# A transformer block on eight cores: the router's spreading products issued in pairs on two quarters of TensorE's rows

## The chip, the cores and the metric

One Trainium2 chip, all eight of its NeuronCores. Each core computes one of the eight sequences of the batch (2048 tokens of 4096 channels); the cores run the same program and exchange nothing. The metric is the device time in microseconds of the slowest core. Below, TensorE is PE (its weight loads are PEld), VectorE is DVE, ScalarE is ACT, GpSimd is POOL and SyncE is SP.

## The reference, cut to what matters

```python
x = x + layernorm(attention(layernorm(x)))          # 32 query heads, 8 key/value heads, causal, rope
# and then, for h = layernorm(x):
routing   = softmax(h @ gate_w.T)                    # 8 numbers for each token
in_scale  = routing @ in_channel_scale               # tokens x 4096
out_scale = routing @ out_channel_scale              # tokens x 4096
out = ((h * in_scale) @ sign(weight).T) * out_scale + bias
x = x + layernorm(out)
```

The two products of the routing have a contraction of 8 only: for each token they blend eight rows of 4096 scales. Each result is as large as the activations themselves.

## The kernel before

The order of the work is written out by hand. `groups` lists the large products: query, key and value groups for tokens 0 to 1023 and then for 1024 to 2047, eight groups "o" (attention's output projection) for either half, and then the eight groups "f" (the sign weights, 512 output channels each) three times: for the token blocks 0 and 1 together, for block 2, and for block 3. A block is 512 tokens. `pass_c` does one group for one block: 128 matmuls of 128x128 by 128x512, in four chunks `c` of the contraction and four token tiles `j`. It yields after every four matmuls. Such a yield is a step, and there are 3584 of them; the groups "f" begin with step 2561.

Everything else is a `Side`: a generator that yields the amount of work done and is advanced after each step, so that its work is spread evenly between two given steps. It only sets the order of the instructions in each engine's queue. The engines take their queues in order, and semaphores hold back what is not ready.

Four sides matter here. `ln23a` (steps 2058 to 2540, beside the groups "o" of the second half) and `ln23b` (2568 to 3050, beside "f" for blocks 0 and 1) each take two blocks through `ln23` (both layer norms of eight token tiles, their transposes to channel-major, the router) and then through `in_scale`. `fin0` (3092 to 3404, beside "f" for block 2) normalizes blocks 0 and 1 and writes them out. `fin2` (3350 to 3500) and the end of the last pass do so for blocks 2 and 3.

The router's weights of a token lie four times in `rt`, in the rows 0 to 7 of each quarter of 32 partitions, zeros filling the rest. `in_scale` makes 32 products for a block, one for each 128 channels `ec`: a weight load of 32 rows of `ics` and a 512-column matmul into one of the two banks `RB` (`next_s` takes them by turns), and then a DVE multiplication of the block's channels by that bank. Quarter `ec // 8` of `ics` is used for eight products, then the next. One product is issued at a time, about one a step. `out_scale` makes one such product for a token tile and 512 output channels, in chunk 2 of `pass_c` just ahead of the tile's eight matmuls; all products of a group use quarter `i // 2` of `ocs`; ACT casts the bank to `osb`, and after chunk 3 `evac_f` multiplies by it on DVE, adds the bias (`bia`, loaded through SP's queue for each group) and takes the statistics: three DVE operations a tile.

The two banks `RB` serve also the transposes of `ln23` (four a tile, each emptied by one ACT copy to `blk`), the router's logits (`gate`), and the transpose of its result to `rt`. Large matmuls use the other six banks.

POOL's queue issues the weight loads (`wsg` from the signs in `wfs`, two groups ahead, each waiting for PE to be done with the buffer) and, in blocks 2 and 3, the reloads of `x2s` (`tail_fetch`), some of which wait for output stores. SP's queue issues the loads and stores of the sides and the bias. `ocs` is loaded once, after attention.

Of the kernel before, what the change touches and what calls it, by code (L numbers as in the profile page):

```python
# [6 lines left out]
F32 = mybir.dt.float32  # L7
BF16 = mybir.dt.bfloat16
FP8 = mybir.dt.float8e4
AF = mybir.ActivationFunctionType  # L10
ALU = mybir.AluOpType
# [16 lines left out]
def f_mm(out, lhsT, rhs, start=True, stop=True):  # L28
    return lambda e: e.matmul(out, lhsT, rhs, start=start, stop=stop)  # L29
# [18 lines left out]
def f_acopy(out, in_):  # L48
    return lambda e: e.copy(out, in_)  # L49


def f_tt(out, a, b, op):
    return lambda e: e.tensor_tensor(out, a, b, op=op)  # L53
# [38 lines left out]
class Prog:  # L92
# [44 lines left out]
    def pe(self, make, waits=(), sig=False):  # L137
        return self.put("tensor", make, waits, "sT" if sig else None, 1)

    def act(self, make, waits=()):  # L140
        return self.put("scalar", make, waits, "sA", 1)

    def dve(self, make, waits=()):
        return self.put("vector", make, waits, "sV", 1)

    def load(self, eng, out, in_, name, waits=()):
        return self.put(eng, f_dma(out, in_), waits, name, 16)
# [49 lines left out]
def build_program():  # L197
    nc = bass.Bass("TRN2", target_bir_lowering=False)
    dt_in = lambda n, s, t: nc.dram_tensor(n, s, t, kind="ExternalInput").ap()
# [6 lines left out]
    wffn = dt_in("wffn", [8, 4, 128, 4096], F32)  # L206
    gate_in = dt_in("gate_in", [128, 256], F32)
    ics_in = dt_in("ics_in", [128, 1024], F32)
    ocs_in = dt_in("ocs_in", [128, 1024], F32)
    bias_in = dt_in("bias_in", [1, E], F32)  # L210
    ident_in = dt_in("ident_in", [128, 128], BF16)
    tri_in = dt_in("tri_in", [128, 128], BF16)
# [12 lines left out]
    K = 1024  # L225
    BASE = 16512
    R0, R1, R2 = BASE, BASE + 32 * K, BASE + 64 * K
# [8 lines left out]
    al = nc.alloc_sbuf_tensor_at  # L236
# [22 lines left out]
    x5 = al("x5", [128, E], F32, offset=R1)  # L259
    o5 = al("o5", [128, E], BF16, offset=R1 + 16 * K)  # L260
    ics = al("ics", [128, 1024], BF16, offset=R1 + 24 * K)
    ocs = al("ocs", [128, 1024], BF16, offset=R1 + 26 * K)
    rt = [al(f"rt{i}", [128, 1024], BF16, offset=R1 + (28 + 2 * i) * K) for i in range(2)]

    xfc = [al(f"xfc{i}", [128, 1024], F32, offset=R1 + i * 6 * K) for i in range(4)]
# [5 lines left out]
    o = F0  # L271
# [25 lines left out]
    o = p_end  # L297
# [3 lines left out]
    osb = [small(f"osb{i}", [128, 512], BF16, K) for i in range(4)]  # L301
    bia = small("bia", [128, 512], F32, 2 * K)
    yst = [small(f"yst{i}", [128, 512], BF16, K) for i in range(3)]
    o = p_end + 2048
# [7 lines left out]
    pe, act, dve, load = p.pe, p.act, p.dve, p.load  # L312
# [7 lines left out]
    def next_s():  # L320
        turn["s"] += 1
        return RB[(turn["s"] - 1) % 2]
# [91 lines left out]
    groups = []  # L414
# [7 lines left out]
    F_FIRST = groups.index(("f", 0, (0, 1)))  # L422
# [22 lines left out]
    def at(idx, f):  # L445
        calls.setdefault(idx, []).append(f)
# [138 lines left out]
    def pass_c(g, kind, i, tb, last, c_inner, before=None):  # L585

        x = blk[{"v": XB, "o": AB, "f": FB}[kind][tb]]
        flush_norms()
        bs = [next_m() for _ in range(4)]
        order = [(c, j) for c in range(4) for j in range(4)]  # L590
        if c_inner:
            order = [(c, j) for j in range(4) for c in range(4)]
        for c, j in order:
            b = bs[j]
            if c == 0 and before:
                before(tb * 4 + j)
            if kind == "f" and c == 2:
                out_scale(i, tb, j)
            tk = None
            for q in range(8):  # L600
                ec = c * 8 + q
                w = []
                if q == 0:
                    w = [w_tok[g, c]] + (xt_tile[tb * 4 + j] if kind == "v" else a_tok[kind, tb][c])
                    if c == 0:
                        w = w + b.free
                tk = pe(f_mm(b.f, x[:, ec * 512 + j * 128:ec * 512 + (j + 1) * 128],
                             chunk(g, c)[:, q * 512:(q + 1) * 512], ec == 0, ec == 31), w, sig=(q == 7))
                if q == 7:
                    xuse["x" if kind == "v" else kind, tb] = [tk]  # L610
                if q % 4 == 3:
                    yield 1
            if j == 3 and last:
                w_next(g, c, [tk])
            if c == 3:
                {"v": evac_v, "o": evac_o, "f": evac_f}[kind](i, tb, j, b, tk)
# [59 lines left out]
    r1_over = [[]]  # L676
# [124 lines left out]
    cst = {}  # L801
    rt_tok = {}
    ev3 = {}

    def load_consts():
        cst["g"] = load("gpsimd", gate[:, :], gate_in[:, :], "cg", r1_over[0])
        cst["i"] = load("gpsimd", ics[:, :], ics_in[:, :], "ci", r1_over[0])
        cst["o"] = load("gpsimd", ocs[:, :], ocs_in[:, :], "co", r1_over[0])

    ln23_in = {}  # L810

# [9 lines left out]
    def ln23(t, more):  # L821
        tb, j = t // 4, t % 4
# [46 lines left out]
        tk = None  # L869
        evs = []  # L870
        for c in range(4):
            b = next_s()
            for q in range(8):
                ec = c * 8 + q
# [12 lines left out]
        x = blk[FB[tb]]  # L887
        b = next_s()
        for ec in range(32):
            tk = pe(f_mm(b.f[:, 0:8], x[:, ec * 512 + j * 128:ec * 512 + (j + 1) * 128],  # L890
                         gate[:, ec * 8:(ec + 1) * 8], ec == 0, ec == 31),
                    ([cst["g"], evs[3]] + b.free) if ec == 0 else (), sig=(ec == 31))
        yield 1
        mx = dve(f_max(rsm[:, 8:9], b.f[:, 0:8], negate=True), [tk])
        yield 0.5
        ex = act(f_acc(rsm[:, 0:8], b.f[:, 0:8], AF.Exp, rsm[:, 8:9], 1.0, rsm[:, 9:10]), [mx])
        b.free = [ex]
        yield 1
        rc = dve(f_rcp(rsm[:, 10:11], rsm[:, 9:10]), [ex])
        r4 = rsb[:, :].rearrange("p (a b) -> p a b", b=32)[:, :, 0:8]  # L900
        rb = dve(f_ts(r4, rsm[:, 0:8].unsqueeze(1).broadcast_to([128, 4, 8]), rsm[:, 10:11], 1.0,
# [11 lines left out]
    def in_scale(tb):  # L913
        x = blk[FB[tb]]
        toks = [[] for _ in range(4)]
        to = (tb % 2) * 512
        for ec in range(32):
            b = next_s()
            g, n = ec // 8, ec % 8
            pr = slice(g * 32, g * 32 + 32)  # L920
            tk = pe(f_mm(b.f, ics[pr, n * 128:(n + 1) * 128], rt[tb // 2][pr, to:to + 512]),
                    [cst["i"]] + rt_tok[tb] + b.free, sig=True)
            v = dve(f_tt(x[:, ec * 512:(ec + 1) * 512], x[:, ec * 512:(ec + 1) * 512], b.f, ALU.mult),
                    [tk] + ev3[tb * 4 + 3])
            b.free = [v]
            toks[g] = [v]
            yield 1
        a_tok["f", tb] = toks

    f_over = {0: [], 1: [], 2: [], 3: []}  # L930
# [18 lines left out]
    ystat = {}  # L949
    ybn_free = [[]]  # L950

    def load_bias(i):
        bia_tok[0] = load("sync", bia[:, :], bias_in[0, i * 512:(i + 1) * 512].partition_broadcast(128),
                          "bia", bia_free[0])

    def out_scale(i, tb, j):
        if j == 0 and tb != 1:
            load_bias(i)
        g = i // 2
        pr = slice(g * 32, g * 32 + 32)  # L960
        n = fin["os"] % 4
        fin["os"] += 1
        b = next_s()
        to = (tb % 2) * 512 + j * 128
        tk = pe(f_mm(b.f, rt[tb // 2][pr, to:to + 128], ocs[pr, (i % 2) * 512:(i % 2) * 512 + 512]),
                [cst["o"]] + rt_tok[tb] + b.free, sig=True)
        ev = act(f_acopy(osb[n][:, :], b.f), [tk] + osb_free[n])
        b.free = [ev]
        osb_tok[tb, j] = (n, ev)

    def evac_f(i, tb, j, b, tk):
        t = tb * 4 + j
# [233 lines left out]
    at(2046, more_banks)  # L1206
    at(2056, after_attention)
    at(2561, o2_gone)
    at(2566, after_out)
    at(3080, after_ln3)  # L1210
    at(3332, block2_over)
# [32 lines left out]
def stage_shared(w_in, w_out, w_ffn, gate_w, ics, ocs, bias):  # L1244
    f32 = np.float32
    wt = np.ascontiguousarray(w_in.T)
    wqk = np.empty((40, 128, 4096), f32)
    for fc in range(40):
        blk = wt[:, fc * 128:(fc + 1) * 128].reshape(32, 128, 128)
        wqk[fc] = blk.transpose(1, 0, 2).reshape(128, 4096)  # L1250

    def stage_w(w):
        n = w.shape[0] // 512
        st = np.empty((n, 4, 128, 8 * 512), f32)
        wtt = np.ascontiguousarray(w.T)
        for b in range(n):
            blk = wtt[:, b * 512:(b + 1) * 512].reshape(32, 128, 512)
            for c in range(4):
                st[b, c] = blk[c * 8:(c + 1) * 8].transpose(1, 0, 2).reshape(128, 8 * 512)
        return st  # L1260

    def stage_s(m):
        st = np.zeros((4, 32, 1024), f32)
        st[:, 0:8, :] = m.reshape(8, 4, 1024).transpose(1, 0, 2)
        return st.reshape(128, 1024)

    gate_stg = np.ascontiguousarray(
        gate_w.T.reshape(32, 128, 8).transpose(1, 0, 2).reshape(128, 256)).astype(f32)
    inv = ROPE_BASE ** (-np.arange(0, D, 2, dtype=f32) / D)
    ang = np.arange(S, dtype=f32)[:, None] * inv[None, :].astype(f32)  # L1270
    c = np.cos(ang).astype(f32).T
    s = np.sin(ang).astype(f32).T
    return dict(
        wqk=wqk, wv=stage_w(w_in[5120:6144]), wout=stage_w(w_out), wffn=stage_w(w_ffn),
        gate_in=gate_stg, ics_in=stage_s(ics), ocs_in=stage_s(ocs),
        bias_in=np.ascontiguousarray(bias, f32).reshape(1, E),
        ident_in=np.eye(128, dtype=BF16NP),
        tri_in=np.triu(np.ones((128, 128), f32)).astype(BF16NP),
        cos_in=np.concatenate([c, c], 0).astype(BF16NP),
        sin_in=np.concatenate([s, -s], 0).astype(BF16NP),  # L1280
    )
# [21 lines left out]
```

How the kernel before makes its waits and increments, by code:

```python
        def f(e, make=make, tgt=tgt, pairs=tuple(pairs)):  # L127
            for (h, v) in pairs:
                e.wait_ge(h, v)
            i = make(e)
            if tgt is not None:
                i.then_inc(*tgt)
# [19 lines left out]
    def wait(self, eng, toks):  # L152
        pairs = tuple((self.sem[t[0]][0], t[1]) for t in toks)
        self.q[eng].append(lambda e, pairs=pairs: [e.wait_ge(h, v) for (h, v) in pairs])
```

## Time and profile before

| | |
|---|---|
| median of three runs | 4134.55 us (4120.65 to 4147.13) |
| profiled execution, its own time | 4127.55 us |
| its span, core 6, the slowest | 4126.0 us |
| spans of the eight cores | 4091.9 to 4126.0 us |
| granted TensorE clock, core 6 | 0.978 |
| busy: PE, DVE, ACT, POOL | 94%, 42%, 35%, 4% |
| mean busy share of the DMA engines, 40 slices | 2 to 9 tenths |

The trace is of core 6. Times are microseconds from the span's start. A busy share of PE of 94% says that some matmul was under way nearly all the time, and not that each had the least possible cost: matmuls overlap in the array, and the time from the start of one to the start of the next is what counts. A row of the view in order of time gives the start, the busy time, the engine, the line, the operation with the tiles that it writes and reads, how many were merged into the row, and in brackets the idle time of that engine just before and what ended it.

### The profile page before, as it was taken

What the parts mean: (1) busy time and instruction counts of PE and PEld (TensorE: products, weight loads), DVE (VectorE), ACT (ScalarE), POOL (GpSimd) and SP (SyncE); (2) the same over time, 40 slices, a digit from 0 to 9 for tenths busy, and PEclk for the clock granted to TensorE, in tenths of its full rate; (3) what the DMA queues carried; (4) which work ended last, traced back from release to release, by engine and by line L of the source; (5) the groups of instructions that cost most, each with busy time, mean ns of one, the idle gap of its engine ahead of it and who ended that gap; (6) DMA issues with size and microseconds to landing.
All of it is one profiled execution on the core that took longest, in us unless ns stands there. A gap on an engine that the chain in (4) does not pass through costs nothing.

```text
span 4126.0 us, 61645 instructions; the slowest of 8 cores (4091.9 to 4126.0 us)
## 1 busy us (share of the span) xinstructions
PE 3870.7 (94%) x22113; PEld 1897.1 (46%) x22448; DVE 1722.9 (42%) x3284; ACT 1428.4 (35%) x2293; POOL 171.7 (4%) x327
## 2 busy tenths in 40 slices
PE   5999999988888999999999999989999999999997
PEld 2444444444444454555555555444444434344343
DVE  5155555755544453122211111334345666543444
ACT  2111111144555433366666666222212212121222
POOL 0000000000000000000000000000000000000110
PEclk8999999999999999999999999999999999999999
DMA  9445656588987834633332233885844534267874
GB/s 230 74 86 101 121 101 125 124 163 179 188 165 154 163 65 83 151 75 75 76 70 61 64 70 100 217 186 152 206 110 159 169 106 168 70 196 226 237 252 166
DMA packets 189945, 565.69 MB, mean 137 GB/s; under 512 B 21328, under 2 KB 96208, under 8 KB 160976
## 3 DMA queue, kind: packets, MB, share of 16 engines
q0 software_dynamic: 46512, 269.05, 34.5%
q1 hardware_dynamic: 143136, 292.68, 22.4%
q8 instruction: 187, 3.06, 0.3%
q14 instruction: 110, 0.90, 0.1%
HBM read 620.95 MB, written 142.61 MB: 185 GB/s over the span
## 4 chain that ended last, share of the span: by engine, by line
PE 76%; DMA 12%; DVE 5%; issue 3%; ACT 3%; SPq 1%; DVEq 0%; ACTq 0%; POOL 0%; POOLq 0%
PE ps L29 74%; DMA Qs<-qst 3%; DMA out<-xfc 3%; PE ps L33 2%; ACT pt L37 2%; DMA o<-out2s 2%; DMA wfs<-sgo 1%; DVE bn L77 1%; DMA x<-xin 1%; SPq L89 1%; DMA bia<-bias_in 1%; DMA wsl<-wv 1%; DVE yt L53 1%; DVE yst L53 1%; DVE t L53 0%
## 5 line engine op out<-in xcount | busy, mean ns | idle before, releaser
L29 PE MATMUL ps<-wsl,blk_r 128*128 128x512 bf16 x4982 | 1214.6, 384 | 47.6 <-DMA wsl<-wv 19.9
L29 PE MATMUL ps<-blk_r,wsl 128*128 128x512 bf16 x4986 | 1177.6, 383 | 12.6 <-DVE t L53 5.4
L37 ACT ACTIVATE pt<-ps,qmx 128x512 bf16<-128x512 f32 (+3 forms) x1280 | 763.0, 622 | 650.1 <-PE ps L29 640.3
L29 PEld LDWEIGHTS ps<-blk_r,wsl 128*128 128x128 bf16 x5120 | 494.1, 99 | 561.5 <-issue 24.0
L29 PEld LDWEIGHTS ps<-wsl,blk_r 128*128 128x128 bf16 x5120 | 478.0, 99 | 533.3 <-issue 78.1
L29 PE MATMUL ps<-qb,k_sb 128*128 128x512 bf16 (+3 forms) x1221 | 416.8, 347 | 65.1 <-ACT pt L37 49.0
L29 PE MATMUL ps<-wsg,blk_kv 128*128 128x512 fp8e4 x2048 | 470.6, 380 | 0.0
L29 PE MATMUL ps<-wsg,blk_r 128*128 128x512 fp8e4 x2048 | 457.2, 381 | 10.6 <-DVE yt L53 10.6
L29 PE MATMUL ps<-v_sb,pt 128*128 128x129 bf16 x4352 | 412.3, 222 | 13.1 <-DVE rec L73 5.1
L53 DVE TENSOR_TENSOR pt<-pt,tri 128x128 bf16<-128x128 bf16 x512 | 113.6, 225 | 697.0 <-ACT pt L37 684.8
L29 PEld LDWEIGHTS ps<-v_sb,pt 128*128 128x128 bf16 x4352 | 318.9, 98 | 140.3 <-issue 8.1
L29 PEld LDWEIGHTS ps<-wsg,blk_r 128*128 128x128 bf16 x2048 | 195.8, 98 | 255.0 <-issue 31.0
L29 PEld LDWEIGHTS ps<-wsg,blk_kv 128*128 128x128 bf16 x2048 | 188.5, 98 | 232.1 <-issue 28.8
L49 ACT CAST osb<-ps 128x512 bf16<-128x512 f32 x128 | 74.7, 585 | 466.4 <-PE ps L29 454.5
L53 DVE TENSOR_TENSOR t<-ps,sinb 64x512 f32<-64x512 f32 x320 | 220.5, 689 | 9.9
L29 PEld LDWEIGHTS ps<-qb,k_sb 128*128 128x128 bf16 x1280 | 125.3, 98 | 211.4 <-issue 111.7
L37 ACT ACTIVATE qsq<-qst 128x512 bf16<-128x512 bf16 x128 | 80.1, 625 | 378.8 <-DVE qst L53 377.4
L53 DVE TENSOR_TENSOR t<-ps,cosb 128x512 f32<-128x512 f32 x160 | 110.2, 689 | 238.6 <-PE ps L29 234.4
L77 DVE BATCH_NORM_STATS2 bn<-x 128x6 f32<-128x512 f32 x256 | 162.6, 682 | 57.4 <-DMA x<-xin 51.4
L37 ACT ACTIVATE mv<-mv,epsc 128x1 f32<-128x1 f32 x64 | 19.0, 297 | 414.4 <-DVE mv L81 414.4
L77 DVE BATCH_NORM_STATS2 bn<-o 128x6 f32<-128x512 bf16 x128 | 78.1, 679 | 180.8 <-DMA o<-out2s 180.8
L41 ACT ACTIVATE sgo<-sgw 128x1024 fp8e4<-128x1024 bf16 x128 | 134.1, 1047 | 51.3 <-DMA wfs<-sgo 42.7
(84 smaller groups left out, 2122.4 us busy)
## 6 DMA issues: line engine op xcount, KB each, us to landing
wsl<-wqk POOLq DMA_DIRECT2D x80, 1024.0 KB, 11.2
x<-xin SPq DMA_DIRECT2D x128, 512.0 KB, 8.7
wsl<-wout POOLq DMA_DIRECT2D x64, 1024.0 KB, 9.9
wsg<-wfs POOLq DMA_DIRECT2D x96, 512.0 KB, 5.2
sgw<-wffn POOLq DMA_DIRECT2D x32, 1024.0 KB, 14.1
x2s<-x SPq DMA_DIRECT2D x64, 512.0 KB, 4.0
wsl<-wv POOLq DMA_DIRECT2D x16, 1024.0 KB, 9.7
Qs<-qst SPq DMA_DIRECT2D x128, 128.0 KB, 7.4
```

The lines of the kernel that those rows point to most:

```text
L29: return lambda e: e.matmul(out, lhsT, rhs, start=start, stop=stop)
L33: return lambda e: e.transpose(out, in_, ident)
L37: return lambda e: e.activation(out, in_, func, bias=bias, scale=scale)
L41: return lambda e: e.activation(out, in_, AF.Sign, saturate=False)
L49: return lambda e: e.copy(out, in_)
L53: return lambda e: e.tensor_tensor(out, a, b, op=op)
L77: return lambda e: e.bn_stats(out, in_)
L89: return lambda e: e.dma_start(out=out, in_=in_)
```

## The change

`in_scale` goes through the channels in another order and issues two products together: for each `n` first quarters 0 and 1, then quarters 2 and 3. Both banks of `RB` must be free before the first matmul of a pair; the second alone signals, and the two multiplications wait for it. A pair yields 2 instead of 1 for each product. `out_scale` is called for `j` 0 and 2 only and makes the products of two token tiles, from quarters `j` and `j + 1`; both banks must be free, one signal, two casts. For that the scales of one group must lie in all four quarters, so `ocs` becomes two tiles of 512 columns, and `load_ocs` loads one tile for each group through POOL's queue, one group ahead: 24 loads in place of one. In the router the maximum and the exponential follow the logits without a yield between them, and a single yield of 2.5 stands behind them.

```diff
-            if kind == "f" and c == 2:
-                out_scale(i, tb, j)
+            if kind == "f" and c == 0 and j == 0 and tb != 1 and g + 1 < len(groups):
+                load_ocs(g + 1)
+            if kind == "f" and c == 2 and j % 2 == 0:
+                out_scale(g, i, tb, j)
...
-        cst["o"] = load("gpsimd", ocs[:, :], ocs_in[:, :], "co", r1_over[0])
+        ocs_free[0] = ocs_free[1] = r1_over[0]
...
-        yield 1
         mx = dve(f_max(rsm[:, 8:9], b.f[:, 0:8], negate=True), [tk])
-        yield 0.5
         ex = act(f_acc(rsm[:, 0:8], b.f[:, 0:8], AF.Exp, rsm[:, 8:9], 1.0, rsm[:, 9:10]), [mx])
         b.free = [ex]
-        yield 1
+        yield 2.5
...
-        for ec in range(32):
-            b = next_s()
-            g, n = ec // 8, ec % 8
-            pr = slice(g * 32, g * 32 + 32)
-            tk = pe(f_mm(b.f, ics[pr, n * 128:(n + 1) * 128], rt[tb // 2][pr, to:to + 512]),
-                    [cst["i"]] + rt_tok[tb] + b.free, sig=True)
-            v = dve(f_tt(x[:, ec * 512:(ec + 1) * 512], x[:, ec * 512:(ec + 1) * 512], b.f, ALU.mult),
-                    [tk] + ev3[tb * 4 + 3])
-            b.free = [v]
-            toks[g] = [v]
-            yield 1
+        for n in range(8):
+            for g0 in (0, 2):
+                bs = [next_s(), next_s()]
+                tk = None
+                for g, b in zip((g0, g0 + 1), bs):
+                    pr = slice(g * 32, g * 32 + 32)
+                    tk = pe(f_mm(b.f, ics[pr, n * 128:(n + 1) * 128], rt[tb // 2][pr, to:to + 512]),
+                            [cst["i"]] + rt_tok[tb] + bs[0].free + bs[1].free, sig=(g != g0))
+                for g, b in zip((g0, g0 + 1), bs):
+                    ec = g * 8 + n
+                    v = dve(f_tt(x[:, ec * 512:(ec + 1) * 512], x[:, ec * 512:(ec + 1) * 512], b.f, ALU.mult),
+                            [tk] + ev3[tb * 4 + 3])
+                    b.free = [v]
+                    toks[g] = [v]
+                yield 2
...
+    def load_ocs(g):
+        n = g % 2
+        ocs_tok[n] = load("gpsimd", ocs[n][:, :], ocs_in[groups[g][1]], f"co{n}", ocs_free[n])
...
-        g = i // 2
-        pr = slice(g * 32, g * 32 + 32)
-        n = fin["os"] % 4
-        fin["os"] += 1
-        b = next_s()
-        to = (tb % 2) * 512 + j * 128
-        tk = pe(f_mm(b.f, rt[tb // 2][pr, to:to + 128], ocs[pr, (i % 2) * 512:(i % 2) * 512 + 512]),
-                [cst["o"]] + rt_tok[tb] + b.free, sig=True)
-        ev = act(f_acopy(osb[n][:, :], b.f), [tk] + osb_free[n])
-        b.free = [ev]
-        osb_tok[tb, j] = (n, ev)
+        bs = [next_s(), next_s()]
+        tk = None
+        for n, b in zip((j, j + 1), bs):
+            pr = slice(n * 32, n * 32 + 32)
+            to = (tb % 2) * 512 + n * 128
+            tk = pe(f_mm(b.f, rt[tb // 2][pr, to:to + 128], ocs[g % 2][pr, :]),
+                    [ocs_tok[g % 2]] + rt_tok[tb] + bs[0].free + bs[1].free, sig=(n != j))
+        ocs_free[g % 2] = [tk]
+        for n, b in zip((j, j + 1), bs):
+            k = fin["os"] % 4
+            fin["os"] += 1
+            ev = act(f_acopy(osb[k][:, :], b.f), [tk] + osb_free[k])
+            b.free = [ev]
+            osb_tok[tb, n] = (k, ev)
...
+    at(2548, lambda: load_ocs(F_FIRST))
```

## Rows read from the trace of the kernel before

**Rows 1.** The page's first lines: busy time, share of the span and instructions.

```profile
span 4126.0 us, 61645 instructions; the slowest of 8 cores (4091.9 to 4126.0 us)
PE 3870.7 (94%) x22113; PEld 1897.1 (46%) x22448; DVE 1722.9 (42%) x3284; ACT 1428.4 (35%) x2293; POOL 171.7 (4%) x327
```

**Rows 2.** Waits of PE, 2600 to 4126 us: total us, times, longest us.

```profile
PE ps L33 <- DVE o L57: 22.5, 6, 10.5
PE ps L29 <- DVE yt L53: 10.6, 2, 7.3
PE ps L29 <- DVE blk_r L53: 5.8, 8, 1.5
```

**Rows 3.** Chain of work that ended last, 3560 to 4126 us: start, us, what.

```profile
3759.00 10.00 DMA out<-xfc
...
3883.18 10.86 DMA bia<-bias_in
...
3931.09 165.24 PE ps L29 x735
```

**Rows 4.** Groups by line: busy us, mean ns | idle before and its releaser.

```profile
L29 PE MATMUL ps<-rt,ics 32*128 32x512 bf16 x128 | 49.3, 385 | 5.8 <-DVE blk_r L53 5.8
L29 PE MATMUL ps<-ocs,rt 32*128 32x512 bf16 x128 | 49.1, 384 | 0.0
```

**Rows 5.** In order of time, one cycle of `in_scale` for block 0.

```profile
2809.25 0.39 PE L29 MATMUL ps<-rt,ics 32*128 32x512 bf16 x1
...
2809.57 1.04 PE L29 MATMUL ps<-wsl,blk_r 128*128 128x512 bf16 x4
2809.74 0.69 DVE L53 TENSOR_TENSOR blk_kv<-blk_kv,ps 128x512 bf16<-128x512 bf16 x1 [0.60 <-PE ps L29]
...
2810.53 0.39 PE L29 MATMUL ps<-rt,ics 32*128 32x512 bf16 x1
```

**Rows 6.** In order of time, products of `out_scale` in a pass of block 0.

```profile
3105.08 0.39 PE L29 MATMUL ps<-ocs,rt 32*128 32x512 bf16 x1
...
3105.39 1.90 PE L29 MATMUL ps<-wsg,blk_kv 128*128 128x512 fp8e4 x8
...
3107.23 0.39 PE L29 MATMUL ps<-ocs,rt 32*128 32x512 bf16 x1
...
3107.70 0.59 ACT L49 CAST osb<-ps 128x512 bf16<-128x512 f32 x1 [1.12 <-PE ps L29]
```

**Rows 7.** PE in order of time: an `in_scale` product directly ahead of an `out_scale` product.

```profile
3562.67 0.39 PE L29 MATMUL ps<-rt,ics 32*128 32x512 bf16 x1
3562.71 0.37 PE L29 MATMUL ps<-ocs,rt 32*128 32x512 bf16 x1
3563.01 1.04 PE L29 MATMUL ps<-wsg,blk_kv 128*128 128x512 fp8e4 x4
3563.99 0.37 PE L29 MATMUL ps<-rt,ics 32*128 32x512 bf16 x1
```

**Rows 8.** In order of time, DVE, `in_scale` of block 3 beside chunk 3.

```profile
3579.07 1.27 DVE L53 TENSOR_TENSOR blk_r<-blk_r,ps 128x512 bf16<-128x512 bf16 x2
...
3582.51 1.27 DVE L53 TENSOR_TENSOR blk_r<-blk_r,ps 128x512 bf16<-128x512 bf16 x2
```

**Rows 9.** The same stretch, PE.

```profile
3579.89 0.37 PE L29 MATMUL ps<-rt,ics 32*128 32x512 bf16 x1 [0.32 <-DVE blk_r L53]
```

**Rows 10.** Groups by line: the copies that empty the transposes' banks.

```profile
L49 ACT COPY blk_r<-ps 128x1024 bf16<-128x1024 bf16 x88 | 86.7, 1019 | 125.4 <-PE ps L33 125.4
```

**Rows 11.** POOL's queue in order of time, blocks 2 and 3.

```profile
3913.33 0.53 POOL L89 DMA_DIRECT2D xtd<-x2s  x1 [35.31 <-DMA out<-xtd]
...
3953.47 0.53 POOL L89 DMA_DIRECT2D wsg<-wfs  x1
...
3971.39 0.53 POOL L89 DMA_DIRECT2D wsg<-wfs  x1 [2.64 <-PE ps L29]
```

**Rows 12.** DMA issues, 3900 to 3990 us: KB each, median us to landing.

```profile
xtc<-x2s POOLq DMA_DIRECT2D x6, 512.0 KB, 16.7
```

More of the change, by code:

```diff
@@ L208, in build_program @@
     ics_in = dt_in("ics_in", [128, 1024], F32)
-    ocs_in = dt_in("ocs_in", [128, 1024], F32)
+    ocs_in = dt_in("ocs_in", [8, 128, 512], F32)
     bias_in = dt_in("bias_in", [1, E], F32)
@@ L261, in build_program @@
     ics = al("ics", [128, 1024], BF16, offset=R1 + 24 * K)
-    ocs = al("ocs", [128, 1024], BF16, offset=R1 + 26 * K)
+    ocs = [al(f"ocs{i}", [128, 512], BF16, offset=R1 + (26 + i) * K) for i in range(2)]
     rt = [al(f"rt{i}", [128, 1024], BF16, offset=R1 + (28 + 2 * i) * K) for i in range(2)]
@@ L950, in build_program @@
     ybn_free = [[]]
+    ocs_tok = [None, None]
+    ocs_free = [[], []]
+    def load_ocs(g):
+        n = g % 2
+        ocs_tok[n] = load("gpsimd", ocs[n][:, :], ocs_in[groups[g][1]], f"co{n}", ocs_free[n])
     def load_bias(i):
@@ L954, in load_bias, with out_scale @@
                           "bia", bia_free[0])
-    def out_scale(i, tb, j):
+    def out_scale(g, i, tb, j):
         if j == 0 and tb != 1:
             load_bias(i)
-        g = i // 2
-        pr = slice(g * 32, g * 32 + 32)
-        n = fin["os"] % 4
-        fin["os"] += 1
-        b = next_s()
-        to = (tb % 2) * 512 + j * 128
-        tk = pe(f_mm(b.f, rt[tb // 2][pr, to:to + 128], ocs[pr, (i % 2) * 512:(i % 2) * 512 + 512]),
-                [cst["o"]] + rt_tok[tb] + b.free, sig=True)
-        ev = act(f_acopy(osb[n][:, :], b.f), [tk] + osb_free[n])
-        b.free = [ev]
-        osb_tok[tb, j] = (n, ev)
+        bs = [next_s(), next_s()]
[12 more added lines that the diff above has]
+            osb_tok[tb, n] = (k, ev)
     def evac_f(i, tb, j, b, tk):
@@ L1265, in stage_s @@
         return st.reshape(128, 1024)
+    ocs_st = np.zeros((8, 4, 32, 512), f32)
+    ocs_st[:, :, 0:8, :] = np.asarray(ocs, f32).reshape(8, 8, 512).transpose(1, 0, 2)[:, None]
     gate_stg = np.ascontiguousarray(
@@ L1274, in stage_shared @@
         wqk=wqk, wv=stage_w(w_in[5120:6144]), wout=stage_w(w_out), wffn=stage_w(w_ffn),
-        gate_in=gate_stg, ics_in=stage_s(ics), ocs_in=stage_s(ocs),
+        gate_in=gate_stg, ics_in=stage_s(ics), ocs_in=ocs_st.reshape(8, 128, 512),
         bias_in=np.ascontiguousarray(bias, f32).reshape(1, E),
```

## The prediction

> **What bounds the kernel now.** I read the page's first lines, then the waits of PE, then the chain of work that ended last, then the two products by line, and then single cycles in order of time. PE is busy 94% of the span [rows 1], and from 2600 us on, where everything that changes lies, it stands still for some 39 us only [rows 2]: the kernel is bound by what PE issues, and a gain has to come out of the time from one matmul to the next. The chain confirms it with one exception: from 3759 us to 3931 us it runs over stores of `fin0` and a late bias load, and then over PE again for 165 us [rows 3]. The reader should see two things in this. The products of the router count 256 and are recorded at 385 ns each [rows 4], which is the recorded duration and not what they cost. And around 3890 us PE is ahead of the DMA queue of SP, so what PE gains just before that is given back.
>
> **What a product costs today.** Between the starts of two large matmuls lie (1.90 - 1.04) / 4 = 0.215 us, from rows of eight and of four [rows 5, 6]. In `in_scale` a product and four large matmuls take 2810.53 - 2809.25 = 1.28 us; less 4 x 0.215 that is 0.42 us for the product [rows 5]. In `out_scale` a product and eight matmuls take 3107.23 - 3105.08 = 2.15 us; less 1.72 that is 0.43 us [rows 6]. So one product costs nearly two large matmuls: 0.215 us of columns, and about 0.2 us in which the array changes from 128 rows to 32 and back.
>
> **What a pair will cost.** The trace holds eight places in which the kernel already issues two such products back to back, where `in_scale` and `out_scale` meet in one step (four for block 2, four for block 3); their quarters differ, 0 or 1 against 3 and 2 against 1 by the code. The second starts 0.04 us behind the first, and the whole cycle with four large matmuls takes 3563.99 - 3562.67 = 1.32 us against 1.28 [rows 7]. I round the second product to 0.03 us (cycles elsewhere in the same stretch take 1.28 to 1.29), so a pair costs 0.45 us. The bounds: 0.42 (second one free) and 0.42 + 0.215 = 0.64 (second one runs after the first). I take 0.45, since its row is the same pair of shapes. The Trainium skill has a shorter distance, in "TensorE: Matmul & The Clock Gate", Part 3 (the mechanism): matmuls on different row groups start about 4 ns apart. By that page 128 pairs would gain some 4 us more; the rows decide here.
>
> **The sum before waits.** Today 248 products cost 0.42 us and the eight that follow another 0.03 us: 104.4 us. Afterwards 128 pairs cost 57.6 us. That is 46.8 us gross, by stage: `ln23a` has 32 pairs of `in_scale` and no `out_scale`, 26.9 - 14.4 = 12.5 us. `ln23b` has 64 pairs of both kinds, 50.6 - 28.8 = 21.8 us. The passes of blocks 2 and 3 have 32 pairs of `out_scale`, 12.5 us.
>
> **What the pairs wait for.** A pair needs both banks free at once, where a single product needed only the older one. *In `ln23a`:* from the first matmul of a pair to its multiplication 0.03 + 2809.74 - 2809.25 = 0.52 us [rows 5], two multiplications 1.27 us [rows 8], and from the first of those being done (3579.07 + 0.64) to PE's start about 0.18 us [rows 8, 9]: 1.97 us. The planner puts pairs at least two steps apart: 8 x 0.215 + 0.45 = 2.17 us. No wait, with 0.2 us to spare. *Beside chunk 3 in `ln23b`:* DVE has two multiplications and one `evac_f` for every two steps, 3582.51 - 3579.07 = 3.44 us [rows 8], and PE waits for it already, 5.8 us in eight waits [rows 2]. About eight pairs lie there; the time is DVE's and they gain nothing: 8 x 0.39 = 3 us lost. *Where `in_scale` meets `out_scale`:* the planner's arithmetic (total 465.2 over 482 steps) puts pairs at the very steps of the four `out_scale` pairs in the two passes concerned. Each of these follows an `in_scale` pair directly and waits for both multiplications, 1.97 - 0.06 = 1.9 us: 4 x 1.9 = 7.6 us. The `in_scale` pair two steps later finds its banks free (0.47 us and two casts of 0.59 us [rows 6] are 1.65 us, less than 2 us). *Where `out_scale` meets the router and the transposes in `ln23b`:* by the same arithmetic two of the other 28 `out_scale` pairs stand right behind a transpose and wait for a copy of 1.02 us [rows 10] and about 0.5 us of hand-over, one stands behind the logits and waits about as long, and some five times a transpose one step later waits up to 0.5 us for the casts: 3 x 1.5 + 5 x 0.4 = 6.5 us. The bounds of all this: nothing, if every hand-over is covered, to twice the sum. I take 17 us.
>
> **What is given back to the DMA queue.** From step 3092 to the bias load that lands at 3894 us PE runs ahead of SP's queue, and DVE, behind that load, holds PE's banks for 10.6 us in two waits [rows 2, 3]. Stores and bias do not come earlier because PE does, so the eight passes of block 2 and the first two of block 3, 20 pairs x 0.39 = 7.8 us, turn into a longer wait in the same place. Of the last 12 pairs one falls where the last layer norm on DVE and ACT sets the end; 11 x 0.39 = 4.3 us remain. Bounds: all 7.8 kept, or the wait grown by as much again.
>
> **The small edits.** The maximum and the exponential move up in the queues of DVE and ACT by one step; what stands behind them waits for later PE work anyway, so nothing, and if that cover is gone, 16 times the 0.86 us of a step. The 23 more loads cost POOL 0.53 us each [rows 11] in a queue that mostly waits for PE. Their wait is for products two groups back, long done when POOL gets there; behind them in the queue stand `wsg` loads with over a group's time to spare. `load_ocs` is itself behind `tail_fetch`, which waited 35.3 us for an output store [rows 11]; that is a rival below. The transposes' waits for DVE, 22.5 us in all [rows 2], lie mostly in `ln23a`'s first two tiles and are not touched; in `ln23b` they may take 1 to 4 us of the gain, within the 17 us' upper bound.
>
> **Sum.** 12.5 + (21.8 - 17) + 4.3 = 21.6 us, 0.5%. The profiled execution took 4127.55 us, which becomes 4106; the median of the three runs is 7 us above it and becomes 4113. I say 4110.
>
> **Rivals.**
> *No wait at all:* the pairs meet other users of the banks as rarely as single products did, and SP's queue moves with PE. For it: PE never waited for a cast. Against it: four meetings follow from the code. Gain 46.8 us, 4088, 9%.
> *Emptying the banks becomes the bound:* the 0.2 us to spare in `in_scale` is consumed by a slower hand-over, and then every pair runs at DVE's pace. For it: the chain is within a tenth of the pitch. Against it: in `ln23a` DVE idles 0.60 us before each multiplication [rows 5]. It decides from 2.17 us on; at the old 2 x 1.28 = 2.56 us all 64 `in_scale` pairs gain nothing. 0.39 us for the 56 that I credit are 22 us: gain 0, 4133. 11%. The Trainium skill names this danger in "TensorEngine Tiling (Array Packing)", PSUM Bottleneck: tiling makes the matmuls faster and not the copies out of PSUM, which may then be the bottleneck. The rows so far bear it out beside chunk 3 only.
> *The second product runs after the first:* pairs cost 0.64 us, 128 x 0.19 = 24 us of the gain go: 4135. Against it stand eight rows like [rows 7]; it remains that those were of two kinds. 5%. This is also the case in which the change does not do what it says.
> *Slower: a late `ocs`.* In block 3 the load for the group after next stands directly behind a `wsg` load that went out at 3953.5 us, because `tail_fetch` held POOL for output stores; it is needed two chunks into the pass whose first chunk ends at 3971.4 us, that is at 3978.3 us [rows 11]. That leaves 24.8 us for a landing that takes up to 16.7 us there [rows 12]. It decides when POOL is held 8 us longer. Held once more for 35 us, PE stands 27 us in that pass; in two passes 54 us less the 22: 4134 + 32 = 4166. 6%. For it: PE comes earlier and the stores do not. Against it: it takes a hold that the trace shows for a single fetch only.
>
> **How the numbers follow.** Forecast 69%, no waits 9%, DVE's pace 11%, serial 5%, late load 6%. The likeliest case runs from 4095 (half of the waits) to 4128 (twice). The range takes in most of the case without waits and of those with no gain: 4088 to 4134. Within 1% (about what a measurement of this kernel can tell) means 4093 to 4176. Faster by over 1% takes at least 41 of the 47 us, the case without waits and a fast run of the forecast: 9%. Slower by over 1% takes the late load in more than two passes, or something not seen: 3%. Within: 88%.
>
> **What would show it.** Right: the second product of each pair starts 0.03 to 0.05 us behind the first; the cycle of a pair with eight large matmuls takes 2.17 us; no waits of PE for `blk_kv`; new waits of PE for `blk_r` of about 1.9 us at four `out_scale` pairs; the wait for `yt` near 3890 us grown to 15 to 20 us. Wrong: a second product 0.2 us behind the first; waits of PE at pairs in `ln23a`; a wait for the `ocs` load; the wait for `yt` unchanged, which would say that SP's queue follows PE.

## The result, and the profile after

The changed kernel takes 4119.1 us in the median of 20 runs, the kernel before 4176.2 us in the median of as many. Many runs of both were lengthened by a lower clock on one die or both; the comparison leaves them out, and in traces with such a die only the four cores of the other are read. The ratio of what is left is **0.9937, with a 95% interval of 0.9917 to 0.9957**: 26 us, some 0.6%. The profiled execution took 4099.0 us.

To see where the time went I cut each trace at three marks, on every core: the first product of `in_scale`, the first of `out_scale`, the last of `in_scale`, and the end. The first stage is `in_scale` of blocks 0 and 1 with the layer norms between; the second holds passes of "f" for blocks 0 and 1 with nearly all of `ln23b`; the third is the last of these passes, blocks 2 and 3, and the end. Means over the cores, in us:

| kernel | first | second | third |
|---|---|---|---|
| before | 298.4 | 491.5 | 522.8 |
| the change | 285.0 | 481.5 | 519.8 |
| before, another execution | 298.5 | 491.0 | 522.5 |
| the change, another execution | 285.0 | 482.9 | 523.0 |

The first stage gains 13.4 us, the second 8 to 10, the third little or nothing. The page's first lines, which answer to [rows 1]:

```profile
span 4097.5 us, 61899 instructions; the slowest of 8 cores (4072.5 to 4097.5 us)
PE 3847.3 (94%) x22448; PEld 1897.5 (46%) x22448; DVE 1716.4 (42%) x3284; ACT 1422.4 (35%) x2293; POOL 183.1 (4%) x350
```

PE's share stays at 94%, in a shorter kernel: PE's busy time is 23 us less, since the time between two matmuls that went had counted as busy. A cycle of `in_scale` in order of time, which answers to [rows 5]:

```profile
2800.41 0.39 PE L29 MATMUL ps<-rt,ics 32*128 32x512 bf16 x2
2800.73 1.90 PE L29 MATMUL ps<-wsl,blk_r 128*128 128x512 bf16 x8
2802.56 0.39 PE L29 MATMUL ps<-rt,ics 32*128 32x512 bf16 x2
```

Two products are merged into a row of 0.39 us, as long as a single one had. The cycle takes 2.15 us; less eight large matmuls at 0.215 us, a pair costs 0.43 us, as much as one product did. DVE in the same cycle:

```profile
2800.91 1.29 DVE L53 TENSOR_TENSOR blk_kv<-blk_kv,ps 128x512 bf16<-128x512 bf16 x2 [0.87 <-PE ps L29]
2803.06 1.28 DVE L53 TENSOR_TENSOR blk_kv<-blk_kv,ps 128x512 bf16<-128x512 bf16 x2 [0.87 <-PE ps L29]
```

It idles 0.87 us of each cycle, so emptying the banks does not set the pace there. The second product of a pair starts 0.002 to 0.007 us behind the first in this trace; the merged rows hide that. The waits of PE from 2600 us on (total, times, longest), which answer to [rows 2]:

```profile
PE ps L29 <- DVE yt L53: 26.4, 3, 15.7
PE ps L29 <- DVE blk_r L53: 15.7, 12, 1.5
PE ps L33 <- DVE o L57: 14.8, 6, 7.7
PE ps L29 <- ACT blk_r L49: 2.5, 2, 1.2
PE ps L33 <- DVE rsb L57: 1.0, 1, 1.0
PE ps L29 <- ACT rsm L45: 0.9, 1, 0.9
```

Against before the wait for `yt` went from 10.6 to 26.4 us and that for `blk_r` from 5.8 to 15.7 us, and two new ones came. These are the slowest cores of the two traces. Over the eight cores the wait for `yt` was 2 to 12 us before (6.3 in the mean) and 10 to 26 us in the change (15.1). A meeting of the two kinds of pairs, in order of time:

```profile
3304.72 0.39 PE L29 MATMUL ps<-rt,ics 32*128 32x512 bf16 x2
3305.22 1.28 DVE L53 TENSOR_TENSOR blk_r<-blk_r,ps 128x512 bf16<-128x512 bf16 x2 [0.87 <-PE ps L29]
...
3306.65 0.39 PE L29 MATMUL ps<-ocs,rt 32*128 32x512 bf16 x2 [1.54 <-DVE blk_r L53]
...
3307.19 1.07 ACT L49 CAST osb<-ps 128x512 bf16<-128x512 f32 x2 [23.82 <-PE ps L29]
...
3308.80 0.39 PE L29 MATMUL ps<-rt,ics 32*128 32x512 bf16 x2
```

The `out_scale` pair stands behind the `in_scale` pair and waits until both multiplications have left the two banks; the next pair finds them free. This happens four times, each with 1.54 us of idle PE. The two long `yt` waits stand in the first two passes of block 3; a short one stands ahead of them:

```profile
3821.50 8.79 PE L29 MATMUL ps<-wsg,blk_r 128*128 128x512 fp8e4 x40 [1.43 <-DVE yt L53]
...
3866.04 10.53 PE L29 MATMUL ps<-wsg,blk_r 128*128 128x512 fp8e4 x40 [15.68 <-DVE yt L53]
3905.67 11.19 PE L29 MATMUL ps<-wsg,blk_r 128*128 128x512 fp8e4 x40 [9.26 <-DVE yt L53]
```

The same 40 matmuls take 8.79 us behind the short wait, 10.53 and 11.19 us behind the long ones. The granted clock had fallen in between, as two stretches of this core show (length, busy time of PE, PEld, DVE, ACT and POOL, granted clock, DMA share, GB/s):

```profile
3852.50:3869.60 17.10, 3.56 (x9) 1.31 (x10) 5.37 (x8) 4.37 (x4) 0.00 (x0) 0.50 0.69 178
3900.30:3910.50 10.20, 4.83 (x12) 1.80 (x13) 6.66 (x12) 1.43 (x3) 1.50 (x3) 0.50 1.02 303
```

PE stood still from 3850.4 us and again from 3896.4 us on, and within each wait the clock went to its lower level, 1.2 GHz, and stayed there past the wait's end. So the two waits cost some 4 us more on this core than their own length.

SP's queue ahead of them:

```profile
3806.65 0.32 SPq L89 DMA_DIRECT2D xfc<-x2s  x1
...
3807.56 0.39 SPq L89 DMA_DIRECT2D out<-xfc  x1
3808.00 0.42 SPq L89 DMA_DIRECT2D bia<-bias_in  x1
3817.08 0.32 SPq L89 DMA_DIRECT2D xfc<-x2s  x1
...
3817.99 0.74 SPq L89 DMA_DIRECT2D out<-xfc  x1
```

Read the gap: the load at 3817.08 goes into a buffer that the store of 3807.56 empties, so it waits for that store to land, and the next store is queued behind that load. From the second store to the fourth from the end, `fin0`'s 32 stores go out one at a time, each only after the landing of the one before. The chain of work that ended last runs over them, to a bias load behind them in the queue:

```profile
3807.56 9.46 DMA out<-xfc
3817.99 16.27 DMA out<-xfc
...
3884.60 18.53 DMA bia<-bias_in
```

### The profile page after: what moved, and what is told of

Its sections match the earlier page's. It is cut to its first block, busy times and chain, and to the rows that moved or that the text cites. A ratio compares the mean times of both kernels' runs of the same rounds, so it can differ in the third digit from the quotient of the medians.

```text
span 4097.5 us, 61899 instructions; the slowest of 8 cores (4072.5 to 4097.5 us)
## 1 busy us (share of the span) xinstructions
PE 3847.3 (94%) x22448; PEld 1897.5 (46%) x22448; DVE 1716.4 (42%) x3284; ACT 1422.4 (35%) x2293; POOL 183.1 (4%) x350
## 4 chain that ended last, share of the span: by engine, by line
PE 75%; DMA 14%; DVE 5%; ACT 2%; issue 2%; SPq 1%; DVEq 0%; another core or an unknown queue 0%; ACTq 0%
PE ps L29 73%; DMA Qs<-qst 4%; DMA out<-xfc 4%; DMA x<-xin 2%; PE ps L33 2%; ACT pt L37 2%; DMA o<-out2s 1%; DVE bn L77 1%; DMA wfs<-sgo 1%; SPq L89 1%; DMA bia<-bias_in 1%; DVE yt L53 1%; DVE yst L53 1%; DVE t L53 1%; DVE x L61 0%
## 5 line engine op out<-in xcount | busy, mean ns | idle before, releaser
L29 PE MATMUL ps<-wsl,blk_r 128*128 128x512 bf16 x5120 | 1230.0, 384 | 38.6 <-DMA wsl<-wv 19.8
L29 PE MATMUL ps<-blk_r,wsl 128*128 128x512 bf16 x5120 | 1196.7, 383 | 5.6 <-DVE t L53 5.6
L29 PE MATMUL ps<-qb,k_sb 128*128 128x512 bf16 (+3 forms) x1280 | 438.9, 349 | 62.3 <-ACT pt L37 48.9
L29 PE MATMUL ps<-wsg,blk_r 128*128 128x512 fp8e4 x2048 | 452.5, 382 | 26.4 <-DVE yt L53 26.4
L29 PE MATMUL ps<-wsg,blk_kv 128*128 128x512 fp8e4 x2048 | 460.6, 380 | 0.0
L29 PEld LDWEIGHTS ps<-wsg,blk_kv 128*128 128x128 bf16 x2048 | 193.5, 98 | 232.0 <-issue 15.1
```

## Experiments

All are compared with runs of the kernel before on the same chip. Stages are means over the cores as above.

**Each half alone.** First the kernel before with the changed `in_scale` only; `out_scale`, its `ocs` and the router as before.

```diff
-            b = next_s()
+                bs = [next_s(), next_s()]
...
-            yield 1
+                yield 2
```

> Only the products over input channels in pairs; the ones over output channels single and from one loading of the scales, as before. Theory (a pair costs 0.43 us where two singles cost 0.84, less waits for the two banks): the stage of the first two blocks, from the first of these products to the first one over output channels, 285 us where it was 298.4; the second stage (to the last product over input channels) loses nearly all of its 32 x 0.41 = 13 us, since eight single products over output channels stand right behind a pair and wait some 1.2 us each for its first multiplication: 488 to 491 us where it was 491.5; the rest as before. Together 14 to 17 us, a ratio of 0.996. Rival (the gain comes from the products over output channels or from their loading): no change in the first stage.

Then the change with the old `in_scale`:

```diff
-                bs = [next_s(), next_s()]
+            b = next_s()
...
-                yield 2
+            yield 1
```

> Only the products over output channels in pairs, with their loads for each group and the router's order as in the change; the ones over input channels single. Theory: the first stage stays at 298.4 us; the second gains 32 x 0.41 = 13 us less about 5 us of waits behind transposes and logits and 4 x 1.2 us behind a multiplication, so 488 us where it was 491.5 and 481.5 with both; from there to the end 3 us, since the wait for the bias takes the rest. Together 6 us, a ratio of 0.9985. Rival (waits for two banks eat what the pairs gain here): second stage not below 491 us.

| | first | second | third | ratio (95%) |
|---|---|---|---|---|
| `in_scale` pairs only | 284.9 | 489.9 | 533.1 | 0.9987 (0.9954 to 1.0019) |
| `out_scale` pairs only | 298.4 | 489.9 | 525.1 | 0.9994 (0.9971 to 1.0017) |

The first stage is `in_scale`'s alone, as expected: 13.5 us and nothing. In the second each half gains 1.6 us and both together 8 to 10. The traces show part of the reason: where pairs of one kind meet single products of the other, eight single products wait 0.95 us each behind a pair in the first kernel, and four pairs 0.94 us each behind a single product in the second, 11.4 us together; where both are pairs, four wait 1.54 us each, 6.2 us.

The third stage came out 10 us longer than before in the first of these kernels, though its instructions there are those of the kernel before. That was not expected; it took back most of what the first stage had gained, and so this half cannot be told from no change by its ratio. PE's waits for `yt` are 8 us of it (14.4 us in the mean over the cores, 6.3 before), and the 32 stores took 296 us from the first issue to the last landing, where they had taken 290. Whether that lies with the kernel or with the one execution that was profiled is open. In the second kernel the third stage did not gain the 3 us expected, and the 6 us expected in all are less than its interval can tell.

**Does the quarter matter?** Both products of a pair on one quarter:

```diff
-                    pr = slice(g * 32, g * 32 + 32)
+                    pr = slice(g0 * 32, g0 * 32 + 32)
...
-            pr = slice(n * 32, n * 32 + 32)
+            pr = slice(j * 32, j * 32 + 32)
```

> The changed kernel with both products of a pair on the same quarter of the rows (half of the scales are then the wrong ones). Theory of overlap: the second product starts 0.21 us behind the first instead of 0.04, a pair costs 0.63 us, the first stage takes 285 + 32 x 0.2 = 291.5 us, the second some 490 us, in all 18 to 22 us more than the change, a ratio to the kernel before of 0.998. Rival (only the saved change between 128 and 32 rows counts, and quarters do not matter): the second product 0.04 us behind the first, ratio 0.9937.

Measured: 291.8, 491.8, 530.4 us, ratio 1.0001 (0.9981 to 1.002). A cycle in order of time:

```profile
2817.52 0.60 PE L29 MATMUL ps<-rt,ics 32*128 32x512 bf16 x2
2818.05 1.90 PE L29 MATMUL ps<-wsl,blk_r 128*128 128x512 bf16 x8
2819.89 0.60 PE L29 MATMUL ps<-rt,ics 32*128 32x512 bf16 x2
```

2.37 us in place of 2.15: the pair costs 0.65 us, the row is 0.21 us longer, and the first stage 6.8 us, some 32 x 0.21. In this trace the second product starts 0.22 us behind the first, in the change some 0.003 us: on one quarter it runs after the first, on two beside it. Both halves of the saving are seen: 0.84 us for two singles, 0.65 us for a pair that shares one change of rows, 0.43 us for one that overlaps too. The ratio is higher than the 0.998 expected, because the third stage took 530 us where I had counted on the change's 520.

**Is it the bias?** The change with the bias of blocks 2 and 3 loaded a group ahead, in two buffers:

```diff
+    bia2 = al("bia2", [128, 512], F32, offset=R1 + 24 * K)
...
-        if j == 0 and tb != 1:
+        if j == 0 and tb == 0:
             load_bias(i)
+        if j == 0 and (tb >= 2 or (tb == 1 and i == 7)):
+            load_ahead((tb - 2) * 8 + i + 1 if tb >= 2 else 0)
...
```

> The changed kernel with the bias of blocks 2 and 3 loaded one group ahead into two buffers. Theory (what the pairs gain in block 2 is given back where DVE waits for a bias that stands late in SP's queue): PE's wait for yt, 26.4 us in the changed kernel, falls below 5 us, and the time from the last product over input channels to the end, 520 us, falls to about 500; a ratio to the kernel before of 0.988 to 0.989. Rival (SP's queue and the DMA engines are the bound of this stretch): the wait comes back at another load or store, ratio 0.993.

Measured: 285.0, 483.4, 526.3 us, ratio 0.997 (0.9944 to 0.9996). The rival holds: the third stage is no shorter. The wait for `yt` fell to 6.2 us on the profiled core, and another came in its place, seen in the waits of PE from 3620 us on:

```profile
PE ps L29 <- DMA ocs<-ocs_in: 10.3, 1, 10.3
PE ps L29 <- DVE yt L53: 6.2, 1, 6.2
PE ps L29 <- ACT osb L49: 3.9, 2, 2.8
```

and its cause on POOL's queue:

```profile
3918.43 0.53 POOL L89 DMA_DIRECT2D xtd<-x2s  x1 [48.39 <-DMA out<-xtd]
3918.95 0.53 POOL L89 DMA_DIRECT2D wsg<-wfs  x1
3919.47 0.55 POOL L89 DMA_DIRECT2D ocs<-ocs_in  x1
```

POOL stood 48 us behind a reload that waits for an output store, with the load of `ocs` behind it. All eight cores waited for `ocs` there, 10.3 to 21.9 us each. So the bias was only where the late stores first reached PE.

**The chain of stores.** `fin0`'s loads go out two pieces ahead in place of three; a load then waits for the store two pieces back.

```diff
-        got = {n: fetch(n) for n in range(3)}
+        got = {n: fetch(n) for n in range(2)}
...
-            if n + 3 < 32:
-                got[n + 3] = fetch(n + 3)
+            if n + 2 < 32:
+                got[n + 2] = fetch(n + 2)
```

First in the change, then in the kernel before:

> The changed kernel with the loads of the first half's final norm issued two pieces ahead in place of three, so that in SP's queue no load waits for the store of the piece just before. Theory (in the passes of blocks 2 and 3 the chain of stores, one at a time through SP's queue, sets the end, and takes what the pairs gain there): PE's wait for yt falls from 26 us to under 8 us, and the time from the last product over input channels to the end, 520 us, becomes 503 to 507; a ratio to the kernel before of 0.989 to 0.991. Rival (the 16 DMA engines are full there, whatever the order): it stays at 515 or more.

> The kernel before with the same loads two pieces ahead. Theory: its wait for yt, 2 to 12 us by core, goes, so 516 us where it was 523, a ratio of 0.9985; and against this kernel the change with the same loads gains the whole 13 us of its 32 pairs in this stretch, 36 us in all. Rival (pairs gain nothing in this stretch, however the stores go): the two differ here by no more than the 3 us that the change gained.

| two pieces ahead | first | second | third | ratio (95%) |
|---|---|---|---|---|
| the change | 285.0 | 483.2 | 503.4 | 0.9895 (0.987 to 0.992) |
| the kernel before | 298.4 | 490.7 | 514.0 | 0.9965 (0.9945 to 0.9984) |

SP's queue in the change with this edit:

```profile
3797.74 0.34 SPq L89 DMA_DIRECT2D out<-xfc  x1
3798.17 0.38 SPq L89 DMA_DIRECT2D xfc<-x2s  x1
...
3803.31 0.34 SPq L89 DMA_DIRECT2D out<-xfc  x1
...
3805.22 0.32 SPq L89 DMA_DIRECT2D xfc<-x2s  x1
```

A load now leaves right behind a store. The waits of PE from 3600 us on are a single row on this core (core 7), and 0 to 3.2 us on the three others that were read:

```profile
PE ps L29 <- DVE yt L53: 1.8, 2, 1.5
```

With the chain undone, pairs gain 10.6 us in the third stage (514.0 less 503.4) where they gained 3 us or nothing. That is what the chain had taken, 2 us less than the 13 I expected. The traces name the rest: without PE's waits, its lower clock and the end behind the last large matmul the stage is 13.3 us shorter, but that end is 1.4 us longer with pairs (23.9 us for 22.5) and the waits for `yt` are some 1 us more. The two ratios divided give 0.993, so the change is worth about 29 us then, where I had expected 36.

**More banks, and four at a time.** Both kernels keep the loads two pieces ahead. The first gives four banks in turn to pairs, transposes and logits:

```diff
-        return RB[(turn["s"] - 1) % 2]
+        return RB[(turn["s"] - 1) % len(RB)]
...
-        MB.extend(VB)
+        RB.extend(VB)
```

> As the changed kernel with loads two pieces ahead, and four banks for pairs, transposes and logits in turn, which leaves four in place of six to the large products. Theory (pairs that need two banks at once wait in the second stage): of 19 us of waits for blk_r, rsm and the copies there some 5 us are left, beside chunk 3, and the stage takes 468 to 472 us where the change has 481.5. Rival (DVE's time sets it and not the banks): the waits come back at yt or at the large products, 480 us.

The second issues four products on four quarters on top of that, with one signal for the four:

```diff
-            for g0 in (0, 2):
-                bs = [next_s(), next_s()]
...
+            bs = [next_s() for _ in range(4)]
...
-                yield 2
+            yield 4
...
-            if kind == "f" and c == 2 and j % 2 == 0:
+            if kind == "f" and c == 2 and j == 0:
```

> As the one with four banks, and four products at a time on all four quarters, one signal. Theory (a group pays one change of rows and 0.02 us for each further product): four cost 0.47 us where two pairs cost 0.86, the first stage takes 285 - 16 x 0.39 = 279 us, the second 460 to 465 us, from there to the end 6 us less than with pairs; a ratio to the kernel before of 0.983 to 0.986. Rival (emptying four banks on one engine is the bound): waits of PE for blk_kv in the first stage, which stays at 285 us.

| | first | second | third | ratio (95%) |
|---|---|---|---|---|
| four banks, pairs | 285.0 | 466.4 | 507.6 | 0.9865 (0.9837 to 0.9892) |
| four banks, fours | 278.2 | 465.9 | 504.7 | 0.983 (0.9801 to 0.9859) |

With four banks the second stage falls by 17 us (from 483.2). The waits of PE there, on core 3:

```profile
PE ps L29 <- DVE yt L53: 7.8, 7, 1.6
PE ps L29 <- DVE blk_r L53: 3.3, 4, 1.2
PE ps L33 <- DVE o L57: 1.1, 2, 0.8
PE ps L33 <- DVE rsb L57: 1.0, 1, 1.0
```

The meetings are gone; some waits beside chunk 3 have moved to the large products, which have two banks fewer. That may also be why the third stage took 507.6 us where 503.4 was possible: PE waits 3 to 9 us for `yt` there, by core. A group of four in order of time:

```profile
2831.64 0.40 PE L29 MATMUL ps<-rt,ics 32*128 32x512 bf16 x4
2831.97 3.63 PE L29 MATMUL ps<-wsl,blk_r 128*128 128x512 bf16 x16
2835.53 0.40 PE L29 MATMUL ps<-rt,ics 32*128 32x512 bf16 x4
```

3.89 less 16 x 0.215 is 0.45 us: four products for little more than one, and 6.8 us less in the first stage. In the second they gain nothing over pairs, and less than expected: PE's waits there rose from 11 to 21 us in the mean over the cores, 8 to 10 us of them for `blk_r`. Whether DVE's time or the number of banks sets these waits was not tried. Fours have the lowest sum of stages of all versions, 1249 us against 1259 with pairs in four banks; the intervals of the two ratios overlap.

**All rows.** This one is the kernel before with loads two pieces ahead, each product over all 128 rows (at both places):

```diff
-            pr = slice(g * 32, g * 32 + 32)
+            pr = slice(0, 128)
```

> The kernel before with loads two pieces ahead, and its single products over all 128 rows in place of 32 (the scales are then sums over four groups of channels, not the right ones). Theory (of the 0.42 us of a single product half is the change between 128 and 32 rows): a product costs 0.215 us, the first stage takes 298.4 - 64 x 0.205 = 285.3 us, as much as with pairs, the second 491.5 - 120 x 0.205 = 467 us or a little more, since single products need one bank only, from there to the end 514 - 13 = 501 us. Rival (the cost is the small product's own, of a load that is not hidden): a product still costs more than 0.3 us, first stage above 291 us.

Measured: 285.6, 473.4, 501.3 us, ratio 0.9866 (0.9826 to 0.9906).

```profile
2800.38 0.38 PE L29 MATMUL ps<-rt,ics 128*128 128x512 bf16 x1
2800.59 1.03 PE L29 MATMUL ps<-wsl,blk_r 128*128 128x512 bf16 x4
2801.45 0.38 PE L29 MATMUL ps<-rt,ics 128*128 128x512 bf16 x1
```

1.07 or 1.08 us a cycle, so 0.21 us for the product, the same as any large matmul and half of what it costs on 32 rows. A single product on all rows costs what half a pair does, with one bank and no partner. So half of the 0.42 us goes with having 32 rows between products of 128. Which part of the change of rows takes the time is not separated. The weight loads (PEld) differ too. The one of the last product in [rows 5], and that of the product at 2801.45 above:

```profile
2810.53 0.09 PEld L29 LDWEIGHTS ps<-rt,ics 32*128 32x128 bf16 x1 [0.42 <-issue]
...
2801.24 0.10 PEld L29 LDWEIGHTS ps<-rt,ics 128*128 128x128 bf16 x1
```

The load of 32 rows starts with its product, that of 128 rows 0.21 us ahead. The second stage took 6 us more than the 467 expected. PE's waits are 4 us of that: 14.9 us in the mean over the cores, against 10.5 with single products on 32 rows. A kernel with the right scales, zeros in the rows that do not belong to a product, was not run.

**Once more.**

> The changed kernel once more, for one look at its last stretch. Theory (the stores' chain in blocks 2 and 3 differs from execution to execution, the stages ahead of it do not): first stage 285.0, second 480 to 485 us, and from there to the end anything between 515 and 530 us where the first look had 519.8. Rival (the last stretch belongs to the kernel): 519 to 521 us.

> The kernel before once more, for the same look. Theory: 298.4, 490 to 493, and from there to the end between 517 and 533 us where the first look had 522.8. Rival: 522 to 524 us.

The third stage was 523.0 us in the change (519.8 at first) and 522.5 us before (522.8). So two executions of one kernel differ here by 3 us or less, and single cores by up to 16 us. The 533.1 us above, for the same instructions as in the kernel before, lie outside that; they are one execution of another kernel, and nothing here tells which of the two made the difference. The second look at the kernel before fits both expectations and tells nothing apart.

## Why the prediction was right or wrong

The time lay in the range and the sum, 21.6 us, came within 5 us of the 26 measured. **What failed is the last step.** I set 1% as what a measurement can tell from no change and put 88% on "within"; the measurement's interval is 0.2% to either side, and 0.63% is a gain clear of it. A forecast of 0.5% was a forecast of a faster kernel, and should have been stated as one. That the sum came so near is in part luck: the second stage gained 3 to 5 us more than forecast, the third 1 to 5 us less.

**The price of a pair: mis-sized by 0.02 us.** I took 0.45 us from the one row where two different products met [rows 7]; pairs cost 0.43 us, and four 0.45 us. The sign that I gave for being right, a second product 0.03 to 0.05 us behind the first, did not show: it was 0.002 to 0.007 us, and 0.04 us only where the two kinds meet in the kernel before. Why these differ is open. The distance of about 4 ns that the Trainium skill gives in "TensorE: Matmul & The Clock Gate", Part 3 (the mechanism), and which I set aside for that row, agrees with the pairs, and the row did not. (It would have been worth 3 us over 128 pairs, not the 4 that I wrote.)

**First stage: right.** 12.5 us forecast, 13.4 measured, with no wait for `blk_kv`. The rival by which emptying the banks sets the pace is refuted there, and the serial rival by the rows of 0.39 us against 0.60 us.

**Second stage: the waits for both banks were mis-sized, 17 us for 12.5.** The waits of PE grew there from 11.6 us (5.8 for `blk_r`, 4.9 for `o`, 0.9 for `rsb`) to 24.1 us, and the stage gained 8 to 10 us in place of 4.8. The places were right: four meetings at the very pairs (each 1.93 us from start to start, 3306.65 - 3304.72, as forecast, but 0.43 us of that the sum had already charged to the pair, so 1.5 us and not 1.9), two pairs behind a transpose (1.25 us each) and one behind the logits (0.9 us). Beside chunk 3 the waits rose from 5.8 to 9.5 us. The five transposes that I let wait 0.4 us each did not wait. Four banks gave 17 us back; the waits for `blk_r` fell from 15.7 to 3.3 us and those behind a transpose or the logits went, so they are shown to be waits for banks.

**Third stage: somewhat less than forecast, and the reason only half right.** I gave 7.8 us back to SP's queue and kept 4.3; 0 to 3 us were kept. The wait for `yt` grew, to 26 us on the slowest core and 15 in the mean, where I said 15 to 20. The lower clock behind the long waits had no place in the sum; it took 4 us on the slowest core, as the rows of 10.53 and 11.19 us show. But I took the bias load for the cause, and loading it earlier gained nothing; the cause is one step ahead of it, the stores that go out one at a time. Undoing that gave the pairs 10.6 us here.

**The slower rival** had a real mechanism: a late `ocs` cost 10 to 22 us on every core once the bias no longer stood ahead of it. In the change itself no core had such a wait. No cost of the small edits was seen; they were not tried alone.

## What to carry to other kernels

Price a small matmul by the time from start to start of its neighbours and not by its recorded duration: here half of a 32-row product's cost went with the change of rows around it. A pair shares that cost, and on two quarters its second product costs next to nothing more; products on all rows do not have it, though here that was shown only with scales that were not the right ones. Issuing several together asks for several banks at one moment; write out which other users of those banks stand in the steps around. Before crediting a gain to a stretch, look whether a chain of stores or loads, each waiting for the one before in one queue, already sets its length: then undo the chain first. A long wait of PE can cost more than its length, since the granted clock may be lower behind it.

## What the runs showed of the hardware

One, two and four products of 32 rows between large matmuls cost 0.42, 0.43 and 0.45 us; two on the same quarter 0.65 us; one on all 128 rows 0.21 us. The second product of a pair on two quarters starts 0.002 to 0.007 us behind the first, on one quarter 0.22 us. While a serial chain of stores set the third stage, it spread over 10 to 31 us on the eight cores of one execution; without the chain it spread over 1 to 8 us on the cores that were read. Behind waits of 15.7 and 9.3 us, in which the granted clock went to 0.50, 40 large matmuls took 10.5 and 11.2 us in place of 8.8.
